# Attention key sums: one second-level addition on GpSimd, one TensorE unit fewer in eight

### Which function is being tuned?

```python
Q = proj(query, Wq, bq)
K = proj(key_value, Wk, bk)
V = proj(key_value, Wv, bv)
scores = jnp.einsum('bhqd,bhkd->bhqk', Q, K) / scale
m = mask[:, None, None, :] == 0
scores = jnp.where(m, jnp.float32(-1000000000.0), scores)
attn = jax.nn.softmax(scores, axis=-1)
ctx = jnp.einsum('bhqk,bhkd->bhqd', attn, V)
```

### What does the change do?

In step 1 of a group (`QUAD = 1`) GpSimd, after the pair addition of a head, also adds the pair sum of step 0 to that of step 1, in place, and counts `quad_summed`. TensorE leaves out part 2 of step 0 and multiplies in part 2 of step 1 the sums of four key tiles, opening `sum_acc` there. The count `pv_done` of step 0 is now given by part 1. The pair additions of step 2, which overwrite step 0's buffers, wait for the second-level addition of their head, and ScalarE's first exponential of step 2 waits for the pair additions of step 0. Steps 3 to 7 are as before.

```diff
+        QUAD = 1
+        quad_done = sem("quad_summed")
...
                     if kt == KT - 1:
                         last.then_inc(o_summed, 1)
-                else:
-                    pe.wait_ge(pair_done, SU * t + GH * (s + 1))
-                    if kp == 0:
+                    if part == 1 and s == QUAD - 1:
+                        last.then_inc(pv_done, 1)
+                elif s != QUAD - 1:
+                    if s == QUAD:
+                        pe.wait_ge(quad_done, GH * (t + 1))
+                    else:
+                        pe.wait_ge(pair_done, SU * t + GH * (s + 1))
+                    opens = kp == 0 or s == QUAD
+                    if opens:
                         pe.wait_ge(sums_taken, 2 * t + hf)
                     for h in range(GH):
                         last = nc.tensor.matmul(dacc[h * DK:(h + 1) * DK], k.ones[:], pair[:, s % 2, h],
-                                                tile_position=(0, h * DK), start=(kp == 0), stop=(kp == KP - 1))
+                                                tile_position=(0, h * DK), start=opens, stop=(kp == KP - 1))
                     last.then_inc(pv_done, 1)
...
+            def quad(h, t):
+                pool.wait_ge(pair_done, SU * t + GH * QUAD + h + 1)
+                nc.gpsimd.tensor_tensor(pair[:, QUAD % 2, h], pair[:, QUAD % 2, h], pair[:, (QUAD - 1) % 2, h], ALU.add).then_inc(quad_done, 1)
+
...
                     pool.wait_ge(exp_done, SU * (t + 1) + i + 1)
+                    if s == QUAD + 1:
+                        pool.wait_ge(quad_done, GH * t + h + 1)
                     nc.gpsimd.tensor_tensor(pair[:, s % 2, h], prob[:, s % 2, h, 0], prob[:, s % 2, h, 1], ALU.add).then_inc(pair_done, 1)
+                    if s == QUAD and h > 0:
+                        quad(h - 1, t)
+                    if s == QUAD and h == GH - 1:
+                        quad(h, t)
...
+                            if s == QUAD + 1:
+                                act.wait_ge(pair_done, SU * t + GH * QUAD)
```

### Where does the old version spend its time?

How to read it: one execution, slowest core, us unless ns; L and a number is a source line. 1 busy time by engine, 2 the same in 40 slices (tenths; PEclk the granted TensorE clock), 3 DMA queues, 4 the chain that set the end, 5 groups by cost and what they waited for, 6 DMA issues and landing times. The chain is left out here.

```text
span 1496.2 us, 34622 instructions
## 1 busy us (share of the span) xinstructions
PE 1429.0 (96%) x14753; PEld 591.1 (40%) x14753; DVE 1260.6 (84%) x1305; ACT 905.4 (61%) x1068; POOL 904.9 (60%) x696
## 2 busy tenths in 40 slices
PE   7999999879999999999999999999989989998998
PEld 3444444323333333333333333333334434443443
DVE  6877777588898989898989899999937789999896
ACT  4332323236767777777777777777777778772554
POOL 7421111058888888888888888888894649930010
PEclk9999999999999999999999999999999999999999
DMA  9665555660353033303330332130026716551982
GB/s 310 204 218 191 175 194 185 186 169 20 79 149 82 21 86 86 84 22 90 86 76 30 90 87 68 38 89 16 20 75 242 271 57 276 231 197 45 360 326 85
DMA packets 123662, 198.74 MB, mean 133 GB/s; under 512 B 11764, under 2 KB 65012, under 8 KB 121984
## 3 DMA queue, kind: packets, MB, share of 16 engines
q1 hardware_dynamic: 114240, 178.30, 38.7%
q10 hardware_dynamic: 5856, 9.44, 1.9%
q0 software_dynamic: 3424, 8.95, 1.8%
HBM read 120.10 MB, written 68.16 MB: 126 GB/s over the span
## 5 line engine op out<-in xcount | busy, mean ns | idle before, releaser
L778 POOL TENSOR_TENSOR x<-x 128x512 f32<-128x512 f32 x512 | 662.0, 1307 | 138.3 <-ACT x L832 134.3
L867 DVE TENSOR_REDUCE row_max<-ring 128x1 f32<-128x1024 f32 x512 | 610.2, 1215 | 79.7 <-PE ring L677 76.6
L832 ACT ACTIVATE x<-ring 128x1024 f32<-128x1024 f32 x512 | 513.9, 1024 | 227.3 <-PE ring L739 225.7
L701 PE MATMUL o_acc<-x,v 128*32 128x512 f32 x2048 | 264.5, 592 | 3.2 <-ACT x L832 2.3
L739 PE MATMUL ring<-ffn_w_int 128*32 128x512 f16 x2560 | 194.4, 380 | 2.2
L677 PE MATMUL ring<-ffn_w_int 128*32 128x512 f16 x2560 | 194.1, 379 | 0.5
L710 PE MATMUL sum_acc<-x,ones 128*32 128x512 f32 x1024 | 132.3, 592 | 1.4 <-POOL x L778 1.4
L677 PE MATMUL ring<-x 128*32 128x512 f16 x1536 | 119.1, 391 | 12.3 <-DVE row_max L867 8.0
L1303 PE MATMUL hid<-ffn_space,ffn_w_int 128*128 128x512 bf16 x512 | 115.7, 379 | 11.1 <-ACT ffn_space L1335 9.4
L739 PEld LDWEIGHTS ring<-ffn_w_int 128*32 128x32 f16 x2560 | 62.8, 96 | 152.5 <-DVE row_max L867 77.7
L739 PE MATMUL ring<-x 128*32 128x512 f16 x1536 | 115.7, 380 | 2.8 <-DVE row_max L867 1.1
(11 more groups left out here) (216 smaller groups left out, 2133.8 us busy)
## 6 DMA issues: line engine op xcount, KB each, us to landing
scratch_G<-gelu_kept SPq DMA_DIRECT2D x48, 512.0 KB, 2.6
gelu_kept<-scratch_G SPq DMA_DIRECT2D x16, 1024.0 KB, 5.9
x<-in_ctxT SPq DMA_DIRECT2D x8, 1024.0 KB, 7.3
x<-in_x SPq DMA_DIRECT2D x8, 1024.0 KB, 9.1
v<-scratch_V SPq DMA_DIRECT2D x16, 512.0 KB, 8.0
ffn_space<-scratch_G SPq DMA_DIRECT2D x8, 1024.0 KB, 6.9
scratch_V<-x SPq DMA_DIRECT2D x28, 256.0 KB, 3.2
out<-x POOLq DMA_DIRECT2D x7, 1024.0 KB, 5.2
```

The lines of the kernel that those rows point to most:

```text
L701: last = nc.tensor.matmul(oacc[h * DK:(h + 1) * DK], v[buf][:, kt, h * DK:(h + 1) * DK], prob[:, s % 2, h, part], tile_position=(0, h * DK ...
L778: nc.gpsimd.tensor_tensor(pair[:, s % 2, h], prob[:, s % 2, h, 0], prob[:, s % 2, h, 1], ALU.add).then_inc(pair_done, 1)
L832: nc.scalar.activation(prob[:, s % 2, h], ring[slot][:], ACT.Exp, scale=SM_SCALE).then_inc(exp_done, 1)
L867: nc.vector.tensor_reduce(mraw[:, i:i + 1], ring[slot][:], AX.XY, ALU.max).then_inc(max_done, 1)
```

### How long did it take before?

| what | us |
|---|---|
| median of 3 runs | 1499.9 (1497.7 to 1502.2) |
| profiled execution, its own time | 1498.0 |
| span of that execution in the profile | 1496.2 |
| TensorE busy | 1429.0 |
| VectorE busy | 1260.6 |
| ScalarE busy | 905.4 |
| GpSimd busy | 904.9 |

### What happened to the run time?

New time over old: 1.0141, so slower.

The changed kernel took 1520.1 us (median of 4, 1519.5 to 1522.5) against 1499.0 for the kernel before: a ratio of 1.0141, 95% interval 1.0120 to 1.0161. That is 21.1 us slower; the prediction had 14, with a range up to 1528. The profiled spans, 1517.7 and 1496.2 us, differ by 21.5.

What follows compares the result with a forecast made beforehand. Full groups were taken as bound by TensorE in steps 0 and 1 and VectorE in 2 and 3, the last by GpSimd. First group +1.2, fourteen +8.0, last +4.8: +14.0 us, 1512.0, predicted 1514 against the median; range 1505 to 1528.

Steps and rivals of the forecast that it cites:

- S(2,0): TensorE's score unit of step 2, head 0; forecast to start 0.28 us earlier.
- M(1,3) and M(2,2): TensorE's maximum units of step 1, head 3, and step 2, head 2; forecast 0.49 us earlier.
- D(1): TensorE's unit that sums step 1; forecast to wait for the last new GpSimd addition, starting 0.91 us later than before.
- The lower end: Full group: 0.43 us of delay stays, VectorE's slack absorbing the rest and the first L895 costing nothing more.
- S(4,0): TensorE's score unit of step 4, head 0; lower forecast 646.76, 0.43 us later than before.
- The upper end: Full group: second L895 in step 3 meets an addition midway, so TensorE is 0.70 us late.
- rival (a): Dearer contention: both L895 meet an addition at its start, 1.57 us each; 1528, or 1530 against the median; chance 0.12.
- Rival (b): Not slower: additions done when TensorE could start step 1's sums; 1494.6, or 1496.5 against the median; chance 0.05.
- Rival (c): Additions in time and each group gains its full 0.86 us; 1488.5, or 1490.4 against the median; chance 0.03.
- Rival (d): Wait is there, but VectorE-set steps absorb it to 0.1 a group; 1505.4, or 1507 against the median; chance 0.10.
- M(2,3): TensorE's maximum unit of step 2, head 3, queued behind step 1's sums; forecast to move from 639.40 to 640.31.
- S(3,1): TensorE's score unit of step 3, head 1; forecast at 642.46, 0.65 us later than before.

Runs made afterwards that it cites:

- half-width run: Changed kernel with second-level additions over 256 of the 512 queries only: 1499.4 us, ratio 0.9991 to the kernel before.
- the run with the last group as before: Changed kernel with the change left out of the last group: 1517.7 us, ratio 1.0107 to the kernel before.
- with the split earlier: Changed kernel with the first L895 (split) one maximum earlier in steps 3 and 7: 1512.9 us, ratio 1.0071 to the kernel before.
- the same edit: Kernel before with the first L895 one maximum earlier in steps 3 and 7: 1495.5 us, ratio 0.9964.
- the substitutes: L890 and both L895 replaced by one-input block transposes: 1483.9 us in the kernel before, 1502.4 in the changed one.
- the TensorE part alone: Changed kernel with step 0's sums left out and no second-level additions: 1496.1 us, ratio 0.997 to the kernel before.
- the GpSimd part alone: Changed kernel with additions written to a spare buffer, TensorE multiplying all eight steps: 1513.6 us, ratio 1.0079 to the kernel before.

### Why was the prediction right, and where it missed?

**Direction and first cause: right.** The removed unit gives 0.29 us at S(2,0) (forecast 0.28) and 0.49 at M(1,3) and M(2,2), the new additions end where forecast, and D(1) moves 0.87 us behind its old place (forecast 0.91). The half-width run shows that the length of the additions decides it.

**First and last group: right.** 1.2 us measured where 1.2 was forecast; 4.4 where 4.8 was, and the run with the last group as before confirms it.

**The step that failed is the size of what stays of the 0.91 us in a full group.** I took 0.57 us, between 0.43 and 0.70; it was 1.14. The lower end rested on "the first L895 meets the end of an add, as before, and costs nothing more"; it did meet an add, 0.09 us before that add ended, but the next one followed without a pause and went first, so that it took 1.61 us and held S(4,0) back by 0.72. The upper end had the second L895 as the dear one; that one took 0.47. Fourteen times 0.57 more than forecast are 8 us, the whole difference between 14 and 21 (the last group being 0.4 cheaper). It is the milder half of rival (a), to which I gave 0.12: one split at full price, not both. I had written that its phase decides by some 0.1 us; it was issued 0.05 us before the add that went ahead of it. With a margin so thin, the middle of two hand values was too confident, and the forecast's own value should have included the dear case for one of the two splits.

**Refunds.** VectorE's slack in step 3, from which the 0.48 us between 0.91 and 0.43 were to come, is real: with the split earlier step 3 took 6.03 us in the changed kernel, against 6.50 in the kernel before and 6.38 there with the same edit. In the changed kernel contention used it up, and step 3 took 6.75. With the substitutes step 3 takes 6.03 us in both kernels, so there is no slack to absorb anything, and the wait less the gain costs 0.90 us. What contention adds to the change is the difference of two: the true instructions cost the changed kernel 1.22 us a group over its substitutes (50.27), and the kernel before 0.96 over its own (49.37). The 0.26 between them make up the rest of the 1.15 of a typical group.

**Exclusion, not sharing.** The dear splits end some 0.3 us after an add, not in proportion to the overlap, and the substitutes with one SBUF input take 0.70 and, on average, 0.43 us, beside adds or not. This agrees with the Trainium skill, page "SBUF — State Buffer", section "Who interferes with whom": a VectorE instruction with two SBUF inputs and a GpSimd one that reads SBUF block each other for a whole instruction.

**Rival (b)**, the additions in time, was forecast at 3.4 us below before; the half-width run came 1.3 below. **Rival (c)** is out, since the TensorE part alone gained 4.6 us and not 13. **Rival (d)** is out: of the 0.90 us by which M(2,3) moved, 0.26 were absorbed by S(3,1) (0.64 later than before), and the split took back more than that.

### What carries over to other kernels?

Moving work from a full engine to one with idle time helps only if that idle time lies where the result is due: here GpSimd had 9 us to spare in a group and was still 1.35 us late (D(1) started at 646.37 and could have at 645.02), because its additions and their user stood one step apart. Before adding work to GpSimd, list the VectorE instructions with two SBUF inputs that run beside it, and ask whether GpSimd pauses behind the addition that each one meets. Where it does, the instruction waits for the rest of that addition; where it does not, price a whole addition more unless the schedule leaves a margin of some tenths of a microsecond. One case in these runs waited for ten. Their place in VectorE's queue is worth trying by itself: one such move gave the kernel before 5.8 us.

### What I had not expected of the hardware

In the last group D(1) waited 3.11 us, longer than any pause in attention before, and TensorE's clock then fell. Its timeline in the changed kernel:

```profile
1110.19 1.85 PE L718 MATMUL sum_acc<-x,ones 128*32 128x512 f32 x8 [3.11 <-POOL x L784]
1111.79 1.10 PE L747 MATMUL ring<-x 128*32 128x512 f16 x8
...
1114.05 0.62 PE L747 MATMUL ring<-x 128*32 128x512 f16 x8
```

and busy time by stretch with the granted clock (the figure before the DMA share):

```profile
1110.20:1114.00 3.80, 3.80 (x24) 1.13 (x28) 0.00 (x0) 1.02 (x2) 3.80 (x4) 0.55 0.00 0
1114.00:1120.00 6.00, 5.69 (x76) 2.11 (x72) 2.11 (x2) 4.97 (x7) 6.00 (x5) 1.00 0.29 74
```

For 3.8 us the granted clock was 0.55, nearly all of it at 1.2 GHz, and the sum unit took 1.60 us from start to start instead of 0.86. It seems to have cost nothing, as GpSimd set the pace: it added from 1102.27 to 1140.98 without a pause, and the last D started 0.06 us behind. The waits of 1.2 us in the other groups left the clock at 1.00. The prediction had not looked for a wait that long in the last group.

The order in which two exclusive instructions go is not settled by which recorded start is the earlier. Take the cases in all traces without substitutes where L890 or L895 started during one addition and the next addition was recorded within 0.45 us behind that start. VectorE went second in all 29 with 0.00 to 0.06 us between the two starts, among them the split at 651.64 and the add at 651.69. It went first in all with 0.08 us or more: one at 0.08, the others from 0.12 on, such as the second split of the changed kernel (0.14) and L910 (0.32). A few hundredths of a microsecond decided here. Why ten additions passed one normalisation in the GpSimd part alone stays open.
